# Inverse roots of the tokens' stage computed for two turns together with normalise one turn later, and the first expert's weights and last rows prepared inside the router's last part

## Chip, cores, metric

One core of one Trainium2 chip (TensorE, VectorE, ScalarE, GpSimd, SyncE) runs one program for the whole computation. The metric is the device time of one execution in microseconds (us). Start times below count from the beginning of the profiled span.

## What is computed

The input is x of shape (128, 125, 256), float32. Cut to what matters, with B = 128 examples, T = 126 tokens:

```python
# tokens: causal convolution of 32 taps along the tokens, then two 256 x 256 projections
s = conv(pad(x), decay_w);  h = (s @ Wv.T + bv * sum(decay_w)) @ Wo.T + bo        # (128, 126, 256)
# states: long convolution of the normalised h, a kernel K per channel from 32 modes
xt = layernorm(h);  h = h + causal_conv(xt, K) + xt * D
# router and experts: two hidden layers of 1024, softmax over 8 experts, best two, 19 slots
x2 = layernorm(h)
p = softmax(relu(relu(x2 @ rW1 + rb1) @ rW2 + rb2) @ rW3 + rb3);  top2, e = top_k(p, 2)
eout[e, b, slot] = relu(x2[token] @ eW1[e] + eb1[e]) @ eW2[e] + eb2[e]
out = h + sum over the kept choices of top2 * eout
```

`layernorm` is (h - mean) / sqrt(var + 1e-5) over the 256 channels.

## The kernel before, in words

Four stages run one after the other, and every engine has to reach the end of a stage before the next begins: tokens (`phase_tokens`), states (`phase_states`), router (`phase_router`), experts (`phase_experts`). Float32 products are made from a high and a low part of each operand (`matmul3`, lines 91 to 95: three matmuls for one product); the low part is the value less its high part, made by a subtraction.

**Tokens.** The 128 examples are 64 pairs (units); a turn is 4 units, so there are 16 turns. In turn i TensorE does the convolution of turn i (L598, into `ps_s`) and then the projection of turn i-1 (L607 and `matmul3`, into `ps_h`). ScalarE copies the convolution to `s_hi` (L428; it waits for the projection of the unit four earlier, which read that buffer), then copies the projection of turn i-1 to `h1`, which is `xn` (L437), and between these copies normalises the examples of turn i-2 in place (L418, eight activations, two for each unit). VectorE makes `s_lo` of turn i (L539), then for turn i-1 the statistics (L547, L551), then the chain of the inverse roots: `rstd_steps` (L112 to L120, 11 steps, each waiting for the one before) and `shift` (L557). TensorE's convolution of the next turn needs `s_lo` of this one (`ps_s` is free then). SyncE stores `h1` (L287) and loads `x_in` of the next turn (L262), in one queue: the loads of turn i+1 wait for the convolution of turn i, the stores of turn i-1 for the copies. The middle turns are loops on TensorE, ScalarE, VectorE and SyncE. Between its turns 1 and 2 VectorE computes `modes()`, and GpSimd, once that is ready (L332), makes the kernel table `kern`: 8 times three products of 1024 elements (L368 to L370), four halving sums (L373) and one more (L376), each step waiting for the last. It stores the table (L384) and loads the first rows of the states' stage (L136), one after every second unit of convolution.

**Router.** 32 groups of 4 examples. In group g TensorE runs both hidden layers, and between their tiles the routing of group g-1: `logits`, `transpose_logits`, `positions`, `gather`. GpSimd makes the middle and low parts of the second layer's output (`low_parts`, L1017 and L1019), for which `logits` waits. After the last group, `after()` on each engine does the routing of group 31 with nothing between. SyncE loads the first expert's `w1_raw` and `w2_raw` (L970, L971) and its rows of groups 0 to 30 during the last group (L978), stores the rows and the meta of group 31 (L927, L930), waits until the rows have landed, and loads the last 76 rows of expert 0 back (L981).

**Experts.** 8 experts with 5 tiles of up to 4 slots (512 columns); the first tile starts when ScalarE has made the high parts of `w1` (L1666) and of `x` (L1669) and VectorE their low parts (L1748, L1752). ScalarE then copies the biases `b1` (L1671, turned by TensorE at L1763) and makes the high part of `w2` (L1672), VectorE its low part (L1756). From the second tile on GpSimd makes the parts of `x` (L1636, L1642) and the next expert's weights.

Of the kernel before, what the change touches and what calls it, by code (L numbers as in the profile page):

```python
# [13 lines left out]
P = 128  # L14
# [7 lines left out]
E = 8  # L22
# [116 lines left out]
def phase_tokens(nc, A, scratch, xn, hankel):  # L139
# [3 lines left out]
    with ExitStack() as ctx:  # L143
# [36 lines left out]
        mv = sb("mv", [T, 2 * STEP, 2])  # L180
        var = sb("var", [T, 2 * STEP])
        rstd = sb("rstd", [T, 2 * STEP])
        newton = sb("newton", [T, 2 * STEP])
        shift = sb("shift", [T, 2 * STEP])
# [207 lines left out]
        def _(act):  # L392
# [19 lines left out]
            def normalise(i, k):  # L412
                if k == 0:
                    wait_apart(act, norm_ready, i + 1, passed_act)
                for j in range(2):
                    n = 2 * k + j
                    b = xn[:, :, bass.ds(2 * (i * STEP + k) + j, 1), :].rearrange("p q o c -> p q (o c)")
                    act.activation(b, b, ACT.Identity, bias=shift[:, n:n + 1], scale=rstd[:, n:n + 1])\  # L418
                       .then_inc(norm_done, 1)

            def turn(i, conv=True, proj=True, norm=True):
                if conv:
# [6 lines left out]
                for k in range(STEP + 1):  # L429
                    if norm and k < STEP:  # L430


                        wait_apart(act, h1_stored[k], 16 * (i - 1), passed_act)
                    if proj and k < STEP:
                        v = (i - 1) * STEP + k
                        wait_apart(act, proj_done, v + 1, passed_act)
                        act.copy(h1[:, :, bass.ds(2 * v, 2), :], ps_h[k][0:T, :].rearrange("p (b q c) -> p q b c", b=2, q=NQ))\  # L437
# [5 lines left out]
            turn(0, proj=False, norm=False)  # L443
# [3 lines left out]
            turn(1, norm=False)  # L447
            with act.Fori(2, TURNS) as i:
                turn(i)
            turn(TURNS, conv=False)  # L450
            turn(TURNS + 1, conv=False, proj=False)

        @block.vector
        def _(dve):
# [79 lines left out]
            def turn(i, conv=True, proj=True):  # L534
                if conv:
# [5 lines left out]
                if proj:  # L541
                    for k in range(STEP):
                        v = (i - 1) * STEP + k
                        wait_apart(dve, h1_ready, v + 1, passed_dve)
                        for j in range(2):
                            b = h1[:, :, bass.ds(2 * v + j, 1), :].rearrange("p q o c -> p q (o c)")
                            dve.bn_stats(stats[:, 2 * k + j, :], b).then_inc(stats_done, 1)  # L547
                    v = (i - 1) * STEP
                    wait_apart(dve, stats_done, 2 * (v + STEP), passed_dve)
# [7 lines left out]
                    dve.scalar_tensor_tensor(shift[:], mv[:, :, 0], -1.0, rstd[:], ALU.mult, ALU.mult)\  # L557
                       .then_inc(norm_ready, 1)


            turn(0, proj=False)
# [3 lines left out]
            with dve.Fori(2, TURNS) as i:  # L565
                turn(i)
            turn(TURNS, conv=False)
# [1318 lines left out]
```

## Time and profile before

| what | value |
|---|---|
| median of 3 runs (lowest to highest) | 3134.23 us (3133.54 to 3142.02) |
| the profiled execution | 3142.58 us, of which the span is 3140.8 |
| busy: TensorE, VectorE, ScalarE, GpSimd | 3011.7, 2101.9, 1050.8, 1230.0 us |
| tokens' stage | 0 to about 250 us |
| states' stage | 250 to about 334 us |
| router | to 2270.8 us |
| experts | 2270.8 to 3140.8 us |

TensorE is busy 96% of the span. Over 332.0 to 2270.8 us it is busy for 1903.8 of 1938.8 us, over 2290.0 to 3140.8 for 836.5 of 850.8, but over 0 to 252 for 192.0 of 252 at a mean granted clock of 0.87. A row of the timeline has the start, the length, engine, line, operation, the tiles and in brackets the idle time of the engine before it with what ended it. In rows of windows the first number is the length of the stretch, then busy time and instructions of TensorE's matmuls and weight loads, VectorE, ScalarE and GpSimd, the granted clock (1.00 is 2.4 GHz, 0.50 is 1.2 GHz), the busy share of the DMA engines, and GB/s.

### The profile page before, as it was taken

Reading aid. Unit: us, or ns where it says so; the run is one execution under the profiler, and the core shown is the slowest. Engines: PE = TensorE matmul, PEld = TensorE weight load, DVE = VectorE, ACT = ScalarE, POOL = GpSimd, SP = SyncE. Lnnn points to the kernel's source line nnn. Section 1 sums busy time; section 2 is a strip of 40 time slices with the busy share of each in tenths; the row PEclk is TensorE's granted clock in tenths of the full one; section 3 lists DMA queues with packets and bytes.
Section 4 is the critical chain, followed back from the end, with each engine's and each line's share of the span. In section 5 each row is a group of like instructions: output and inputs, shape, how many; then the busy total and the mean of one; then the engine's idle time right before and its main releaser. Section 6 shows DMA issues by size and latency. Waiting matters only on the chain. (4 is left out here: it accounts for less than half of the span.)

```text
span 3140.8 us, 49137 instructions
## 1 busy us (share of the span) xinstructions
PE 3011.7 (96%) x15899; PEld 2520.4 (80%) x15899; DVE 2101.9 (67%) x4436; ACT 1050.8 (33%) x1932; POOL 1230.0 (39%) x1039
## 2 busy tenths in 40 slices
PE   7887799999999999999999999999699999999998
PEld 6886688888888888888888888888578888888887
DVE  6878656556656656656656656656387788778875
ACT  3565333233233233233233233233233333233322
POOL 3931132222322322322222222222267667766755
PEclk8898899999999999999999999999899999999999
DMA  4467611221221221221221221220223331343232
GB/s 128 139 176 209 213 56 43 68 58 42 64 62 42 62 64 42 62 64 42 62 64 42 62 64 42 62 64 29 79 41 82 86 87 23 84 88 82 24 60 33
DMA packets 272399, 227.28 MB, mean 72 GB/s; under 512 B 86856, under 2 KB 260386, under 8 KB 268242
## 3 DMA queue, kind: packets, MB, share of 16 engines
q1 hardware_dynamic: 246204, 191.23, 20.8%
q0 software_dynamic: 24336, 34.68, 6.9%
q8 instruction: 51, 0.84, 0.1%
q10 hardware_dynamic: 1766, 0.20, 0.0%
q14 instruction: 42, 0.34, 0.0%
HBM read 117.66 MB, written 108.40 MB: 72 GB/s over the span
## 5 line engine op out<-in xcount | busy, mean ns | idle before, releaser
L93 PE MATMUL ps_m<-a_hi,w_hi 128*128 128x512 f32 x2048 | 806.0, 394 | 0.0
L95 PE MATMUL ps_m<-a_hi,w_lo 128*128 128x512 f32 x2048 | 797.6, 389 | 0.0
L94 PE MATMUL ps_m<-a_lo,w_hi 128*128 128x512 f32 x2048 | 797.1, 389 | 0.0
L1054 ACT ACTIVATE relu<-ps_m,rb 128x512 f32<-128x512 f32 x512 | 352.6, 689 | 1188.0 <-PE ps_m L95 1187.3
L1017 POOL CAST a_part<-a_rest 128x512 bf16<-128x512 f32 x256 | 193.7, 757 | 1356.0 <-DVE a_rest L1187 1356.0
L95 PEld LDWEIGHTS ps_m<-a_hi,w_lo 128*128 128x128 f32 x2048 | 384.4, 188 | 80.8
L93 PEld LDWEIGHTS ps_m<-a_hi,w_hi 128*128 128x128 f32 x2048 | 384.6, 188 | 79.2
L94 PEld LDWEIGHTS ps_m<-a_lo,w_hi 128*128 128x128 f32 x2048 | 384.7, 188 | 77.3
L1184 DVE CAST a_part<-relu 128x512 bf16<-128x512 f32 x256 | 109.3, 427 | 485.1 <-ACT relu L1054 483.4
L1796 PE MATMUL ps_o<-d_w,d_a_hi 128*128 128x512 f32 x1216 | 429.5, 397 | 0.0
L1693 ACT ACTIVATE d_relu<-ps_d,d_b 128x512 f32<-128x512 f32 (+1 forms) x320 | 208.8, 665 | 559.4 <-PE ps_d L95 534.8
L1798 PE MATMUL ps_o<-d_w,d_a_lo 128*128 128x256 f32 x1216 | 341.3, 281 | 0.0
L1019 POOL TENSOR_TENSOR a_part<-a_rest,a_part 128x512 bf16<-128x512 f32 x256 | 325.5, 1271 | 20.5
L1711 DVE TENSOR_TENSOR d_a_lo<-d_relu,d_a_hi 128x512 fp32r<-128x512 f32 (+1 forms) x320 | 321.9, 1006 | 11.0
L1796 PEld LDWEIGHTS ps_o<-d_w,d_a_hi 128*128 128x128 f32 x1216 | 228.5, 188 | 54.7
L1709 DVE CAST d_a_hi<-d_relu 128x512 fp32r<-128x512 f32 (+1 forms) x320 | 228.9, 715 | 61.1 <-ACT d_relu L1693 60.0
L93 PE MATMUL ps_d<-d_x_hi,d_w_hi 128*128 128x512 f32 (+1 forms) x640 | 245.3, 383 | 9.3 <-ACT d_relu L1693 5.0
L95 PE MATMUL ps_d<-d_x_hi,d_w_lo 128*128 128x512 f32 (+1 forms) x640 | 243.6, 381 | 0.0
L94 PE MATMUL ps_d<-d_x_lo,d_w_hi 128*128 128x512 f32 (+1 forms) x640 | 243.5, 380 | 0.0
L1798 PEld LDWEIGHTS ps_o<-d_w,d_a_lo 128*128 128x128 f32 x1216 | 229.9, 189 | 1.3
L1179 DVE TENSOR_TENSOR a_lo<-relu,a_hi 128x512 fp32r<-128x512 f32 x256 | 202.9, 793 | 8.8
L93 PE MATMUL ps_m<-xT_hi,w_hi 128*128 128x512 f32 x512 | 204.7, 400 | 2.6 <-DVE xT_lo L1166 2.6
(271 smaller groups left out, 4581.7 us busy)
## 6 DMA issues: line engine op xcount, KB each, us to landing
rows_scratch<-rows SPq DMA_DIRECT2D x32, 608.0 KB, 6.0
d_rows<-rows_scratch SPq DMA_DIRECT2D x7, 2432.0 KB, 8.7
w_raw<-in_L_ffn_eW SPq DMA_DIRECT2D x16, 1024.0 KB, 11.3
h_scratch<-xn SPq DMA_DIRECT2D x64, 252.0 KB
result<-c_h SPq DMA_DIRECT2D x32, 504.0 KB
turned_scratch<-c_h SPq DMA_DIRECT2D x31, 512.0 KB, 2.6
xT_raw<-turned_scratch SPq DMA_DIRECT2D x124, 128.0 KB, 2.8
c_h<-h_scratch SPq DMA_DIRECT2D x31, 504.0 KB
```

The source lines that it names most:

```text
L93: pe.matmul(out, w_hi, x_hi, start=start, stop=False)
L94: pe.matmul(out, w_hi, x_lo, start=False, stop=False)
L95: return pe.matmul(out, w_lo, x_hi, start=False, stop=stop)
L1017: pool.tensor_copy(a2_part[1][:, t], rest).then_inc(a2_mid_ready, 1)
L1019: pool.tensor_tensor(a2_part[2][:, t], rest, a2_part[1][:, t], ALU.subtract).then_inc(a2_low_ready, 1)
L1054: act.activation(relu[:, t % RELU], ps_m[t % MM][:, 0:GW], ACT.Relu, bias=bias[:, t:t + 1]).then_inc(relu_done, 1)
L1179: dve.tensor_tensor(a1_lo[:, t], relu[:, t % RELU], a1_hi[:, t].bitcast(F32), ALU.subtract)\
L1693: act.activation(relu[:, t % RELU, 0:n], ps_m[t % MM][:, 0:n], ACT.Relu, bias=b1[:, bass.ds(e * HC + t, 1)]).then_inc(relu_done, 1)
L1709: dve.tensor_copy(a_hi[s][:, t, 0:n], relu[:, t % RELU, 0:n]).then_inc(hi_ready, 1)
L1711: dve.tensor_tensor(a_lo[s][:, t, 0:n], relu[:, t % RELU, 0:n], a_hi[s][:, t, 0:n].bitcast(F32), ALU.subtract).then_inc(lo_ready, 1)
L1796: pe.matmul(ps_o[r][:, 0:2 * C], a_hi[s][:, k, rows_at], w2[q][:, k].rearrange("p h c -> p (h c)"), start=(k == 0), stop=(k == HC - 1))
L1798: last = pe.matmul(ps_o[r][:, 0:C], a_lo[s][:, k, rows_at], w2_hi[q][:, k], start=False, stop=(k == HC - 1), skip_group_check=True)
```

## The change

In the tokens' stage the turns 0 to 13 form seven pairs, and 14 and 15 stand alone: nine chains in the place of sixteen, on up to 16 columns instead of 8, two sets of `rstd` and `shift`. VectorE runs a pair's chain after the second turn's statistics. ScalarE normalises turn i-3 instead of i-2 in turn i, and turns 14 and 15 at the end, after the stores of all four slots. Its loop and VectorE's are written out; TensorE's and SyncE's stay.

At the end of the router ScalarE waits for the first expert's weights and the rows of groups 0 to 30 (`first_in`), makes the high parts of `w1` and `w2` ahead of `copy_logT`, and copies the biases behind it; VectorE makes the three low parts ahead of `choose`, and at the end copies the last 76 rows of expert 0 on chip from `rows` to `d["rows"]`. TensorE turns the biases ahead of the last `logits`; they are loaded early in the router. The last store of rows and meta moves into the experts' stage, where SyncE waits for both before its loads, and VectorE before it writes the first tile's last part.

```diff
+        together = [(i, i + 1) for i in range(0, TURNS - 2, 2)] + [(TURNS - 2,), (TURNS - 1,)]
+        def place_of(i):
+            g = next(n for n, turns in enumerate(together) if i in turns)
+            return g, 2 * STEP * (i - together[g][0])
@@ tokens, ScalarE
             def normalise(i, k):
+                g, at = place_of(i)
                 if k == 0:
-                    wait_apart(act, norm_ready, i + 1, passed_act)
+                    act.wait_ge(norm_ready, g + 1)
...
-                    if norm and k < STEP:
-                        wait_apart(act, h1_stored[k], 16 * (i - 1), passed_act)
-                    if proj and k < STEP:
+                    if i >= 3 and k < STEP:
+                        act.wait_ge(h1_stored[k], 16 * (i - 1))
+                    if 0 < i <= TURNS and k < STEP:
...
-                    if norm and k > 0:
-                        normalise(i - 2, k - 1)
+                    if 3 <= i <= TURNS and k > 0:
+                        normalise(i - 3, k - 1)
...
-            with act.Fori(2, TURNS) as i:
+            for i in range(1, TURNS + 1):
                 turn(i)
-            turn(TURNS, conv=False)
-            turn(TURNS + 1, conv=False, proj=False)
+            for i in (TURNS - 2, TURNS - 1):
+                for k in range(STEP):
+                    act.wait_ge(h1_stored[k], 16 * TURNS)
+                    normalise(i, k)
@@ tokens, VectorE
                     for n in range(2 * STEP):
-                        dve.bn_aggr(mv[:, n, :], stats[:, n, :]).then_inc(aggr_done, 1)
-                    dve.wait_ge(aggr_done, 2 * (v + STEP))
-                    wait(dve, norm_done, 2 * v)
-                    ch = Chain(dve, rstd_chain, (i - 1) * RSTD_STEPS)
-                    rstd_steps(ch, dve, mv[:, :, 1], var[:], rstd[:], newton[:])
+                        dve.bn_aggr(mv[:, at + n, :], stats[:, n, :]).then_inc(aggr_done, 1)
+                    if i - 1 == together[gr][-1]:
+                        dve.wait_ge(aggr_done, 2 * STEP * i)
+                        if gr >= 2:
+                            dve.wait_ge(norm_done, 2 * STEP * (together[gr - 2][-1] + 1))
+                        ch = Chain(dve, rstd_chain, gr * RSTD_STEPS)
+                        n = slice(0, at + 2 * STEP)
+                        rstd_steps(ch, dve, mv[:, n, 1], var[:, n], rstd[gr % 2][:, n], newton[:, n])
@@ router, SyncE
+            sp.dma_start(d["b1_rows"], A["L0_ffn_eb1"].rearrange("e (k p) -> (e k) p", p=P)).then_inc(d["b1_in"], 16)
             move_turned(1)
...
-            store_rows(NG - 1)
-            sp.wait_ge(rows_stored, 16 * NG)
-            load_rows(slice((B - GB) * CAP, B * CAP)).then_inc(d["first_rows_in"], 16)
             sp.wait_ge(d["first_in"], 48)
-            sp.wait_ge(meta_stored, 16 * NG)
+            sp.wait_ge(meta_stored, 16 * (NG - 1))
@@ router, ScalarE, after()
+                act.wait_ge(d["first_in"], 48)
+                for c in range(CC):
+                    act.copy(d["w1_hi"][0][:, c], d["w1_raw"][:, c]).then_inc(d["first_hi"], 1)
+                act.copy(d["w2"][0][:, :, 0], d["w2_raw"][:]).then_inc(d["first_hi"], 1)
                 copy_logT(NG - 1)
+                act.wait_ge(d["b1_done"], 1)
+                act.copy(d["b1"], ps_m[0][:, 0:E * HC]).then_inc(d["b1_ready"], 1)
@@ router, VectorE, after()
+                for c in range(CC):
+                    dve.wait_ge(d["first_hi"], c + 1)
+                    ins = dve.tensor_tensor(d["w1_lo"][0][:, c], d["w1_raw"][:, c], d["w1_hi"][0][:, c].bitcast(F32), ALU.subtract)
+                ins.then_inc(d["w_ready"], 1)
+                dve.wait_ge(d["first_hi"], CC + 1)
+                dve.tensor_tensor(d["w2"][0][:, :, 1], d["w2_raw"][:], d["w2"][0][:, :, 0].bitcast(F32), ALU.subtract)\
+                   .then_inc(d["w_ready"], 1)
                 choose(NG - 1)
...
+                for c in range(CC):
+                    dve.wait_ge(rows_copied, PIECES * (NG - 1) + GB * (c + 1))
+                    dve.tensor_copy(d["rows"][:, c, (B - GB) * CAP:], rows[:, c, 0].rearrange("p b s -> p (b s)"))\
+                       .then_inc(d["first_rows"], 1)
@@ router, TensorE, after()
+                pe.wait_ge(d["b1_in"], 16)
+                pe.wait_ge(relu_done, (NG - 1) * TILES + NT + NT - MM + 1)
+                pe.transpose(ps_m[0][:, 0:E * HC], d["b1_rows"], w["ident"][0:E * HC, 0:E * HC]).then_inc(d["b1_done"], 1)
                 logits(NG - 1)
@@ experts
+            sp.dma_start(rows_dram[:, :, at:B * CAP], d["last_rows"][:].rearrange("p c e b s -> p (c e) (b s)"))\
+              .then_inc(rows_stored, 16)
+            sp.dma_start(meta_dram[(B - GB) * 32:B * 32, :], d["last_meta"][:]).then_inc(meta_stored, 16)
+            sp.wait_ge(rows_stored, 16 * NG)
+            sp.wait_ge(meta_stored, 16 * NG)
...
-            for c in range(CC):
-                act.copy(w1_hi[0][:, c], w1_raw[:, c]).then_inc(first_hi, 1)
-            act.wait_ge(first_rows_in, 16)
+            act.wait_ge(d["first_rows"], CC)
...
-            act.wait_ge(b1_done, 1)
-            act.copy(b1[:], ps_m[0][:, 0:E * HC]).then_inc(b1_ready, 1)
-            act.copy(w2_hi[0], w2_raw[:]).then_inc(first_hi, 1)
...
+                    if isinstance(e, int) and e == 0 and j == 0 and t == HC - 1:
+                        dve.wait_ge(rows_stored, 16 * NG)
```

## Rows read from the trace of the kernel before

**Rows 1.** Timeline of TensorE, tokens' stage: start, us, engine, line, operation, [idle before].
```profile
53.57 6.37 PE L598 MATMUL ps_s<-conv,x_in 125*128 125x126 f32 x32 [7.32 <-DVE s_lo L539]
...
91.40 3.73 PE L598 MATMUL ps_s<-conv,x_in 125*128 125x126 f32 x32
...
107.39 6.75 PE L598 MATMUL ps_s<-conv,x_in 125*128 125x126 f32 x32 [5.65 <-DVE s_lo L539]
...
120.58 3.73 PE L598 MATMUL ps_s<-conv,x_in 125*128 125x126 f32 x32
...
182.28 6.84 PE L598 MATMUL ps_s<-conv,x_in 125*128 125x126 f32 x32 [3.21 <-DVE s_lo L539]
```

**Rows 2.** Waits of TensorE up to 262 us: us in total, times, longest.
```profile
PE ps_s L598 <- DVE s_lo L539: 30.6, 6, 7.3
...
PE ps_s L598 <- DMA x_in<-in_x: 2.6, 2, 1.6
```

**Rows 3.** Timeline of VectorE: first and last instruction of three inverse root chains.
```profile
40.87 0.17 DVE L115 TENSOR_SCALAR var<-mv 126x8 f32<-126x8 f32 x1
...
43.09 0.17 DVE L557 SCALAR_TENSOR_TENSOR shift<-mv,rstd 126x8 f32<-126x8 f32 x1
...
98.22 2.33 DVE L115 TENSOR_SCALAR var<-mv 126x8 f32<-126x8 f32 x1 [0.29 <-ACT xn L418]
...
106.16 0.17 DVE L557 SCALAR_TENSOR_TENSOR shift<-mv,rstd 126x8 f32<-126x8 f32 x1
...
171.17 0.17 DVE L115 TENSOR_SCALAR var<-mv 126x8 f32<-126x8 f32 x1
...
181.05 0.31 DVE L557 SCALAR_TENSOR_TENSOR shift<-mv,rstd 126x8 f32<-126x8 f32 x1
```

**Rows 4.** Timeline of GpSimd beside the second of these chains.
```profile
98.12 2.40 POOL L369 TENSOR_TENSOR prod<-ui,vi 128x1024 f32<-128x1024 f32 x1
...
106.51 2.35 POOL L368 TENSOR_TENSOR prod<-ur,vr 128x1024 f32<-128x1024 f32 x1
```

**Rows 5.** Timeline of ScalarE and GpSimd at the end of the tokens' stage.
```profile
238.47 1.09 ACT L418 ACTIVATE xn<-xn,shift,rstd 126x256 f32<-126x256 f32 x2 [1.58 <-DVE shift L557]
...
246.07 4.04 ACT L418 ACTIVATE xn<-xn,shift,rstd 126x256 f32<-126x256 f32 x8 [2.60 <-DVE shift L557]
...
250.38 3.50 POOL L671 MEMSET toep<- 62x512 f32 x4 [26.60 <-POOLq L143]
```

**Rows 6.** Timeline of ScalarE, router's last part and experts' start.
```profile
2250.30 0.59 ACT L1059 COPY logT<-ps_x 128x512 f32<-128x512 f32 x1 [6.05 <-PE ps_x L1356]
...
2263.37 0.38 ACT L1073 COPY meta<-ps_x 128x152 f32<-128x152 f32 x1
2270.83 1.99 ACT L1666 CAST d_w_hi<-w_raw 128x1024 fp32r<-128x1024 f32 x2 [7.08 <-PEq L747]
2272.73 2.29 ACT L1669 CAST d_x_hi<-d_rows 128x512 fp32r<-128x512 f32 x2
```

**Rows 7.** Timeline of SyncE there: DMA issues.
```profile
2264.20 1.20 SPq L930 DMA_DIRECT2D meta_scratch<-meta  x1
```

**Rows 8.** Timeline of TensorE there.
```profile
2247.50 2.75 PE L1356 MATMUL ps_x<-a_part,w 128*32 128x512 bf16 x24 [3.98 <-POOL a_part L1019]
...
2276.52 0.77 PE L93 MATMUL ps_d<-d_x_hi,d_w_hi 128*128 128x512 f32 x1 [3.27 <-DVE d_x_lo L1752]
```

**Rows 9.** Timelines of VectorE, then GpSimd, where the two overlap.
```profile
2229.03 1.22 DVE L1197 TENSOR_TENSOR x_part<-x_rest,x_part 126x1024 bf16<-126x1024 f32 x1
...
2276.96 2.85 DVE L1756 TENSOR_TENSOR d_w<-w_raw,d_w 128x2048 fp32r<-128x2048 f32 x1 [0.55 <-ACT d_w L1672]
...
2229.28 1.44 POOL L1017 CAST a_part<-a_rest 128x512 bf16<-128x512 f32 x1 [5.58 <-DVE a_rest L1187]
...
2246.29 1.15 POOL L1019 TENSOR_TENSOR a_part<-a_rest,a_part 128x512 bf16<-128x512 f32 x1
```

**Rows 10.** Busy time by engine, granted clock, DMA share, GB/s in a stretch.
```profile
2240.00:2245.00 5.00, 3.52 (x16) 2.59 (x14) 0.69 (x2) 0.69 (x1) 1.77 (x2) 1.00 0.19 77
```

More of the change, by code:

```diff
@@ L179, in phase_tokens @@
         stats = sb("stats", [T, 2 * STEP, 6])
[L180 to L184, printed above, removed]
+        mv = sb("mv", [T, 4 * STEP, 2])
+        var = sb("var", [T, 4 * STEP])
+        rstd = [sb(f"rstd{n}", [T, 4 * STEP]) for n in range(2)]
+        newton = sb("newton", [T, 4 * STEP])
+        shift = [sb(f"shift{n}", [T, 4 * STEP]) for n in range(2)]
+        together = [(i, i + 1) for i in range(0, TURNS - 2, 2)] + [(TURNS - 2,), (TURNS - 1,)]
+        def place_of(i):
+            g = next(n for n, turns in enumerate(together) if i in turns)
+            return g, 2 * STEP * (i - together[g][0])
         far_space = ExitStack()
@@ L532, in modes, with turn @@
                 dve.tensor_scalar(m["ci"], m["ci"], 2.0, None, ALU.mult).then_inc(modes_ready, 1)
-            def turn(i, conv=True, proj=True):
-                if conv:
+            def turn(i):
+                if i < TURNS:
                     for k in range(STEP):
@@ L564, in _ @@
             modes()
-            with dve.Fori(2, TURNS) as i:
+            for i in range(2, TURNS + 1):
                 turn(i)
-            turn(TURNS, conv=False)
         @block.tensor
@@ L856, in phase_router @@
         rows_copied = sem("rows_copied")
-        rows_stored = sem("rows_stored")
+        rows_stored = d["rows_stored"]
         meta_chain = sem("meta_chain")
@@ L1439, in expert_buffers @@
         "b2": sb("d_b2", [P, 2, C]),
-        "b1_rows": sb("b1_rows", [E * HC, P]),
-        "b1": sb("d_b1", [P, E * HC]),
+        "room": sb("d_room", [E * HC, P]),
+        "room2": sb("d_room2", [P, E * HC]),
         "x_lo": [sb(f"d_x_lo{q}", [P, CC, n], F32R) for q in range(2)],
@@ L1747, in _ @@
                 dve.wait_ge(first_hi, c + 1)
-                ins = dve.tensor_tensor(w1_lo[0][:, c], w1_raw[:, c], w1_hi[0][:, c].bitcast(F32), ALU.subtract)
-            ins.then_inc(w_ready, 1)
-            for c in range(CC):
-                dve.wait_ge(first_hi, CC + c + 1)
                 ins = dve.tensor_tensor(x_lo[0][:, c].rearrange("p (s b) -> p s b", s=SPT), first_tile(c),
@@ L1754, in _ @@
             ins.then_inc(x_ready, 1)
-            dve.wait_ge(first_hi, 2 * CC + 1)
-            dve.tensor_tensor(w2_lo[0], w2_raw[:], w2_hi[0].bitcast(F32), ALU.subtract).then_inc(w_ready, 1)
             in_turns(dve, turn)
@@ L1761, in _ @@
         def _(pe):
-            pe.wait_ge(b1_in, 16)
-            pe.transpose(ps_m[0][:, 0:E * HC], b1_rows[:], w["ident"][0:E * HC, 0:E * HC]).then_inc(b1_done, 1)
-            pe.wait_ge(b1_ready, 1)
+            pe.wait_ge(d["b1_ready"], 1)
             def layer1(e, j, q):
@@ L1859, in build @@
             d = expert_buffers(nc, space)
-        d |= {n: ctx.enter_context(nc.semaphore(f"d_{n}")) for n in ("first_in", "first_rows_in")}
+        d |= {"b1_rows": spare[0:E * HC, 0:P], "b1": spare[:, P:P + E * HC]}
+        d |= {n: ctx.enter_context(nc.semaphore(f"d_{n}")) for n in ("first_in", "first_rows", "first_hi", "w_ready", "b1_in", "b1_done", "b1_ready",
+                                                                  "rows_stored", "meta_stored")}
         phase_router(nc, A, scratch, w, raw, raw2_in, xn, y_stored, h1_first, h1_first_in, small["raw3"], small_in, filled, result, d)
```

56 lines of the change are left out of this document (27 added, 29 removed).

## The prediction, before any run of the changed kernel

> **What bounds the kernel now.** I read the windows by stage first (the table above): router and experts are TensorE's own work at 96 to 98%, so only two places can give time, the tokens' stage and the seam between router and experts. Then TensorE's timeline in the tokens' stage. A turn without a wait lasts from 91.40 to 101.74 us, which is the next start 107.39 less its idle 5.65: 10.3 us [rows 1]. The wait is for `s_lo`: 30.6 us over six waits; `x_in` adds 2.6 in two [rows 2]. A convolution after such a wait takes 6.4 to 6.8 us where one without takes 3.7: TensorE comes back at 1.2 GHz, and the whole turn takes 13.2 us (107.39 to 120.58) [rows 1]. `s_lo` is late because VectorE is still in its chain. Where GpSimd does nothing a chain takes 2.4 us (40.87 to 43.26). Six chains start between 98 and 172 us, beside GpSimd's products; the first takes 8.1 us and the last 10.2 [rows 3], the others 7.2, 9.6, 6.3 and 7.3; their mean is 8.1. GpSimd's pieces last up to 2.4 us, and its round of eight ends where the next begins, at 106.51 [rows 4]: a blocked step ends with a piece, the next passes at once, the one after is blocked again. At the seam TensorE stands from the last `gather` to 2276.52 [rows 7, 8], while the last rows go out to memory and come back.
>
> **Tokens, step by step.** Call C(i) the start of TensorE's convolution of turn i: C3 = 53.57, C6 = 91.40, C7 = 107.39, C8 = 120.58, C12 = 182.28 [rows 1]. Before, two kinds alternate. In a turn that was on time the chain begins 6.8 us after C (98.22 less 91.40) and convolution resumes 1.1 us after its end (107.39 less 106.33), so 7.9 + 8.1 = 16.0 us. The next turn, at the lower clock, takes 13.2, and its own chain is hidden: VectorE found all copies done and started early. A pair costs 6.8 + D + 1.1 + 13.2 = 21.1 + D, D being only the first chain.
> After, the same sum stands for each pair in which the chain runs, and the chain taken away is mostly the hidden one. So I count no "half of the stalls". What is gained:
> (1) The chain of turn 0 stands ahead of `modes()`, on the path that ends in C3 (idle 7.32): 2.4 us [rows 1, 3], and GpSimd starts and ends its table 2.3 us earlier. C3 = 51.3.
> (2) Turn 3 has no chain and turn 4's falls on GpSimd's short pieces; I price it at 3.4, between 2.4 and 8.1, nearer to the quiet one. C4 = 51.3 + 13.2 = 64.5, C5 = 74.8, C6 = 74.8 + 6.8 + 3.4 + 1.1 = 86.1, C7 = 96.4. Before, C7 was 107.39: 11 us by here.
> (3) Chains of turns 6, 8, 10: C13 = 96.4 + 3 x 21.1 + (D6 + D8 + D10) = 159.7 + the sum. Before, C13 = 182.28 + 13.2 = 195.5. At the mean the sum is 24.3 and C13 = 184.0: 11.5 us gained. At the shortest chain (6.3) it is 18.9, gain 17; at 10.2 it is 30.6, gain 5. Which pieces a chain meets depends on its start in GpSimd's 10.8 us round; my three starts fall on different parts of it, so I take the mean. Turn 12's chain starts after GpSimd's end.
> (4) Turns 13 to 15 are held by `x_in` and by TensorE, and keep their length.
> (5) The end. Eight more activations stand behind the last copies, 4.04 us. ScalarE today waits 1.58 and 2.60 us for the last two `shift` [rows 5]; both waits go, since what is normalised meanwhile has had its roots for two turns. 4.2 against 4.0: nothing. The new wait on all stores has nothing queued behind it but these normalises, and the loop's last store has landed before 249 us today, for the fourth of the eight goes through without a gap. Bounds 0 to 4.
> Costs of nothing: the chain on 16 columns instead of 8 (a step is 0.17 us and its length is nearly all fixed; at most 12 steps by 0.03), the loops written out, which take 0.3 us of issue per late turn away.
> Tokens: 11.5 us, from 5 to 17.
>
> **The seam.** Before: ScalarE's meta copy ends at 2263.75, its first instruction of the experts' stage is at 2270.83, and TensorE's first matmul follows 1.9 + 3.8 us later at 2276.52 [rows 6, 8]; of this 3.79 is from the high part of `x` (2272.73) on. After, with the rows copied on chip (two copies of 76 columns, 0.2 us each, the second behind the last rows copy and beside the meta copy), the stage can end at 2263.75 plus 0.3 for the hand-over (250.11 to 250.38 at the end of the tokens' stage [rows 5]): ScalarE makes the high part of `x` at 2264.1 and TensorE starts at 2267.9. That is 8.6 us earlier. Stores of rows and meta, issued at 2263.6 and 2264.20 today [rows 7] with all landed by 2270.8, now run beside the first tile; VectorE's wait for them stands at the eighth part of that tile, 13 us after TensorE's start, behind 5 us of need. SyncE's loads for expert 1 wait behind them and leave about 2273, in place of 2280, where they had waited for the low part of `w2`.
> What moves into the router's tail: ScalarE is free from its last relu, 2244.25, to 2250.30 (idle 6.05) [rows 6]; 1.99 for `w1` and as much for `w2` end at 2248.2. `first_in` has landed: the DMA share of 2240 to 2245 is 0.19, one us of traffic [rows 10]. The biases' copy and transpose lie in idle time. VectorE has 1.22 twice (by the 1.22 us of a subtraction of 1024 elements) and up to 2.85 for `w2` [rows 9]. But `logits` (2247.50) waits for GpSimd's last cast and subtraction [rows 8], and the two exclude each other: the cast beside VectorE's subtraction of 2229.03 took 1.44 us and ended 0.5 after it [rows 9]. In turns: `w1_lo` 2245.5 to 2246.7, cast to 2247.3, `w1_lo` to 2248.5, GpSimd's subtraction 1.15 to 2249.7, `w2_lo` to 2252.1. `logits` starts at 2249.7, 2.2 us late; `choose`, which also waits for 2.2 us more, finds VectorE free. Bounds: 0.8, if GpSimd yields once and is let through twice, and 4.6, if VectorE's three go first.
> Here the Trainium skill speaks against the change ("SBUF — State Buffer", "Who interferes with whom"): an operation of VectorE with two SBUF inputs and a GpSimd operation that reads SBUF share a port, and the one that starts second is blocked to the end of the first. By the row, the trace agrees (1.44 us); by the rule alone each of the three subtractions could stand ahead of GpSimd's work, which is the upper bound.
> Seam: 8.6 - 2.2 = 6.4 us, from 4 to 8.
>
> **Sum.** 11.5 + 6.4 = 18 us (17.9). The profiled execution took 3142.6, 8.4 above the median; from it 3124.7, from the median 3134.2 - 17.9 = 3116.3. One of the three timed runs was also near 3142, so a median of few runs can move by that, and the range has to allow it.
>
> **Rivals.**
> A. The long pieces and the port: D6 + D8 + D10 near 30.6 and `logits` 4.6 us late, 5 + 4 = 9 us: 3125. For it: the last chain took 10.2 [rows 3]; against: four of six took under 8.2.
> B. `x_in` takes over in the turns that have no chain: in turns 14 and 15 the load arrived 2.6 us late in all [rows 2]. If each of five such turns is 1.3 late, 6.5 of the 11.5 go: 3123. Against: there the first loads of the states' stage ran beside them.
> C. The pairs help more, since fewer late turns also mean fewer at 1.2 GHz: each of three late turns that stays under the wait that lowers the clock gives 2.9 more: 3107. Against: the expected waits are 4 to 6 us, and after 3.21 the convolution took 6.84 [rows 1].
> D. Slower: two engines' turns written out have to be fetched. The place is the tokens' stage, 13 turns; in the straight-line code before 53 us steps follow each other at 0.2 us (the chain of 40.87, 12 steps in 2.4) [rows 3], so I price it at nothing. If each turn paid X on the path, 1.4 us would cancel the 18, and 2.1 makes it slower by 0.3%; at 2.5 the time is 3149.
> E. The seam doesn't shorten, because the hand-over waits for the stores after all: 3125, less 0 to 2.2 more lost.
>
> **Chances.** Forecast 0.66, A 0.10, B 0.09, C 0.07, D 0.04, E 0.04. The forecast's own bounds (5 to 17 and 4 to 8) give 3109 to 3125; with C and A or B and the spread of runs the range is 3105 to 3127. About 0.3% (9.4 us, below 3124.8) is what a measurement can tell. Most of the forecast, C and B lie below it, part of A and E too: faster 0.84, same 0.12, slower 0.04.
>
> **What would show it.** Chains of VectorE in turns 6, 8, 10 at 6.3 to 10.2 us, three or four waits of TensorE for `s_lo` of 4 to 6 us and none in the odd turns up to 5; C3 at 51.3, C13 at 178 to 190, the tokens' stage ending near 238.5. The first expert matmul near 26.6 us after the end of the router's hidden layers, in place of 33.0 (from 2247.50 less 3.98 to 2276.52), with GpSimd's last cast and subtraction ending 2.2 us later against the last relu. The forecast is wrong if C7 has not moved by about 11, if TensorE waits for `x_in` between 70 and 110 us, or if ScalarE's first weights copy waits for `first_in`.

## The result, and the profile after

The changed kernel takes 3113.39 us (median of 4 runs, 3112.01 to 3114.82), the kernel before beside it 3135.22 (3133.54 to 3142.02): ratio 0.9927, 95% interval 0.9915 to 0.9939, so 22 us or 0.7% faster. The profiled execution took 3112.01 us, its span 3110.2; the one of before had a span of 3140.8. These two are 30.6 us apart, more than the medians, because the profiled execution of before was one of the long ones.

The table cuts each span at three places that can be read in every trace: the first `toep` copy of VectorE (end of the tokens' stage), the start of the last `logits` less its idle time (end of the router's hidden layers), and the first expert matmul. The seam lies between the last two, the experts between the third and the end of the span. "Chains" is how many inverse root chains the tokens' stage has.

| kernel | chains | span | tokens end | states and router | `logits` idle | seam | experts |
|---|---|---|---|---|---|---|---|
| before | 16 | 3140.8 | 250.41 | 1993.11 | 3.98 | 33.00 | 864.28 |
| before, second profile | 16 | 3135.1 | 243.99 | 1993.87 | 3.97 | 33.01 | 864.23 |
| after | 9 | 3110.2 | 232.43 | 1993.50 | 5.45 | 26.45 | 857.82 |
| after, second profile | 9 | 3112.9 | 236.34 | 1992.45 | 5.45 | 25.64 | 858.47 |

The 30.6 us are 18.0 in the tokens' stage, 6.55 in the seam, 6.46 in the experts, less 0.4 in between. The second profiles, 22.2 us apart, are the fairer pair: 7.65, 7.37, 5.76 and 1.4. The tokens' stage is what differs from run to run of one code, by 4 to 6 us; the seam differs by 0.8, the experts by 0.7.

Where TensorE waited up to 262 us (answering rows 2):

```profile
PE ps_s L603 <- DVE s_lo L544: 17.3, 4, 5.9
...
PE ps_s L603 <- DMA x_in<-in_x: 5.1, 3, 4.2
```

The convolutions of TensorE (answering rows 1), turns 3, 7, 8, 9, 10, 12, 13, 14 and 15:

```profile
50.60 5.46 PE L603 MATMUL ps_s<-conv,x_in 125*128 125x126 f32 x32 [4.69 <-DVE s_lo L544]
...
93.49 3.96 PE L603 MATMUL ps_s<-conv,x_in 125*128 125x126 f32 x32
...
106.75 3.84 PE L603 MATMUL ps_s<-conv,x_in 125*128 125x126 f32 x32 [2.70 <-DVE s_lo L544]
...
117.02 3.73 PE L603 MATMUL ps_s<-conv,x_in 125*128 125x126 f32 x32
...
133.28 6.75 PE L603 MATMUL ps_s<-conv,x_in 125*128 125x126 f32 x32 [5.91 <-DVE s_lo L544]
...
160.75 6.67 PE L603 MATMUL ps_s<-conv,x_in 125*128 125x126 f32 x32 [3.96 <-DVE s_lo L544]
...
173.85 3.73 PE L603 MATMUL ps_s<-conv,x_in 125*128 125x126 f32 x32
...
184.80 4.21 PE L603 MATMUL ps_s<-conv,x_in 125*128 125x126 f32 x32 [0.61 <-DMA x_in<-in_x]
...
199.81 5.49 PE L603 MATMUL ps_s<-conv,x_in 125*128 125x126 f32 x32 [4.20 <-DMA x_in<-in_x]
```

Six waits of 30.6 us for `s_lo` became four of 17.3, before turns 3, 8, 10 and 12; turns 4 to 7, 9, 11 and 13 have none. Turn 7 starts 13.9 us earlier than before, turn 13 starts at 173.85 where it had started at 195.5. Behind that `x_in` is late: 0.61 at turn 14 and 4.20 at turn 15.

The chain in VectorE's turn 6, which serves turns 4 and 5 and stands behind C7 (answering rows 3; two of its twelve steps and the last), and GpSimd's pieces beside it:

```profile
100.38 1.15 DVE L118 TENSOR_TENSOR newton<-rstd 126x16 f32<-126x16 f32 x1
101.56 0.17 DVE L119 SCALAR_TENSOR_TENSOR newton<-newton,var 126x16 f32<-126x16 f32 x1
...
103.91 2.19 DVE L564 SCALAR_TENSOR_TENSOR shift<-mv,rstd 126x16 f32<-126x16 f32 x1
```
```profile
100.18 3.13 POOL L379 TENSOR_TENSOR prod<-prod 128x512 f32<-128x512 f32 x4
...
103.71 2.36 POOL L374 TENSOR_TENSOR prod<-ur,vr 128x1024 f32<-128x1024 f32 x1
```

`shift`, a 126x16 operation that takes 0.17 us elsewhere, takes 2.19: it starts behind the product of 103.71 and ends 0.03 us after it. The chains of turns 6, 8 and 10 take 6.4, 9.4 and 7.4 us (from 99.72, 123.25 and 152.69 on); the other six fall on short pieces or on none and take 2.4 to 3.0.

The seam (answering rows 6, 8 and 9): TensorE, then GpSimd, then VectorE.

```profile
2231.38 2.75 PE L1378 MATMUL ps_x<-a_part,w 128*32 128x512 bf16 x24 [5.45 <-POOL a_part L1022]
2234.82 1.87 PE L1386 MATMUL ps_r<-fold,logT 128*128 128x8 f32 x8 [0.69 <-ACT logT L1062]
...
2252.38 0.77 PE L93 MATMUL ps_d<-d_x_hi,d_w_hi 128*128 128x512 f32 x1 [5.80 <-DVE d_x_lo L1772]
```
```profile
2227.80 1.43 POOL L1020 CAST a_part<-a_rest 128x512 bf16<-128x512 f32 x1 [3.59 <-DVE a_rest L1197]
2229.31 2.01 POOL L1022 TENSOR_TENSOR a_part<-a_rest,a_part 128x512 bf16<-128x512 f32 x1
```
```profile
2227.55 2.76 DVE L1322 TENSOR_TENSOR d_w_lo<-w_raw,d_w_hi 128x1024 fp32r<-128x1024 f32 x2
2230.23 3.24 DVE L1325 TENSOR_TENSOR d_w<-w_raw,d_w 128x2048 fp32r<-128x2048 f32 x1
```

The `logits` stand 5.45 us instead of 3.98, since GpSimd's cast and subtraction take 1.43 and 2.01 us between VectorE's subtractions. The first expert matmul comes 26.45 us after the end of the hidden layers instead of 33.0.

Inside the experts: the waits of TensorE from 0.2 us before the first expert matmul, the first fence of before up to 30 us behind it, the second of after up to 100 us behind it.

```profile
PE ps_d L93 <- ACT d_relu L1693: 4.8, 3, 2.3
PE ps_d L93 <- DVE d_x_lo L1752: 3.3, 1, 3.3
```
```profile
PE ps_d L93 <- DVE d_x_lo L1772: 5.8, 1, 5.8
PE ps_d L93 <- ACT d_relu L1715: 0.8, 1, 0.8
```

Before, TensorE stood 4.8 us for `d_relu` in the first expert; after, only 0.8.

### The profile page after: what moved, and what is told of

The parts are those of the page before. It is cut to its first block and busy times, and to the rows that moved or that the text cites. A ratio compares the mean times of both kernels' runs of the same rounds, so it can differ in the third digit from the quotient of the medians.

```text
span 3110.2 us, 48178 instructions
## 1 busy us (share of the span) xinstructions
PE 3003.9 (97%) x15899; PEld 2514.8 (81%) x15899; DVE 2066.0 (66%) x4354; ACT 1050.1 (34%) x1932; POOL 1228.8 (40%) x1039
## 5 line engine op out<-in xcount | busy, mean ns | idle before, releaser
L1715 ACT ACTIVATE d_relu<-ps_d,spare 128x512 f32<-128x512 f32 (+1 forms) x320 | 208.4, 665 | 551.6 <-PE ps_d L95 526.9
## 6 DMA issues: line engine op xcount, KB each, us to landing
w_raw<-in_L_ffn_eW SPq DMA_DIRECT2D x16, 1024.0 KB, 11.1
```

Of the source, the lines that this page charges most:

```text
L1715: act.activation(relu[:, t % RELU, 0:n], ps_m[t % MM][:, 0:n], ACT.Relu, bias=b1[:, bass.ds(e * HC + t, 1)]).then_inc(relu_done, 1)
```

## The experiments

**1. The kernel before again, and its loops written out.** The first is the kernel before under another name. The second has one edit, on ScalarE and on VectorE:

```diff
-            with act.Fori(2, TURNS) as i:
+            for i in range(2, TURNS):
...
-            with dve.Fori(2, TURNS) as i:
+            for i in range(2, TURNS):
```

> The kernel before, unchanged, profiled once more, because its first profiled execution (3142.6 us) lies 8.4 above the median. If what differs is where GpSimd's pieces fall on VectorE's chains, a profile near 3134 has the tokens' stage ending near 242 in place of 250 and all other stages within 1 us. If it is something else (the experts' start, where VectorE and GpSimd block each other), the tokens' stage ends near 250 and the experts' stage is some 8 us shorter.

> The kernel before with only the loops of ScalarE and VectorE in the tokens' stage written out. My theory: 0.3 us of issue for each of at most six late turns, 1 to 3 us less than before and no more (ratio 0.999 to 1.000). The rival, that writing the loops out brings a good part of the tokens' 18 us: 5 us or more (ratio below 0.9985). The other rival, that written-out turns cost fetches: slower.

Before again: ratio 0.9994 (0.9981 to 1.0008). In its profile turn 7's convolution starts at 106.76 and turn 8's at 120.11, within 0.7 us of rows 1, but turn 13 follows at 187.38 where the first profile had 195.5, and the stage ends at 243.99. Written out: 0.9990 (0.9981 to 1.0000), stage end 243.26, waits for `s_lo` 28.7 us. So writing the loops out costs nothing and saves at most a few us, and the first profile of before has a tokens' stage 6 to 7 us longer than these two. Such long executions are not rare: of the 30 of the kernel before that were timed beside these, 14 took more than 3141 us. Of the ten with the loops written out none did (3134.16 to 3136.21); why is not shown.

**2. Each half alone.** "Tokens only" is the changed kernel with router and experts as before; "seam only" is the kernel of the written out loops with the changed router and experts.

> The kernel before with the whole change of the tokens' stage and nothing of the seam. My theory (chains off the path and fewer convolutions at 1.2 GHz): the stage ends near 232 as in the changed kernel, 10 to 18 us less than before by the clock of the runs, and the experts' stage is as long as before (864 us from its first matmul). The rival, that the experts' 6.5 us come from the time at which they start: 858 here too.

> The changed kernel with the tokens' stage of before, its two loops written out as in unrolled_only. My theory: the seam gives 6.5 us and the experts' start 6.4, because the low part of the second weights no longer stands beside GpSimd's first pieces: from the end of the hidden layers to the first expert matmul 26.5 us in place of 33.0, and the experts' stage 858 in place of 864; 12 to 14 us less than before. The rival, that only the seam counts: 6 to 7 us.

Tokens only: 0.9967 (0.9955 to 0.9980), about 10 us. Seam only: 0.9959 (0.9945 to 0.9973), about 13 us. The product is 0.9926, and the whole change gave 0.9927: the halves add up. By the cuts:

| kernel | tokens end | `logits` idle | seam | experts |
|---|---|---|---|---|
| loops written out | 243.26 | 3.97 | 33.47 | 864.21 |
| tokens only | 233.38 | 3.97 | 32.95 | 864.69 |
| seam only | 241.94 | 5.46 | 25.64 | 857.95 |

The 6.3 us of the experts (864.21 less 857.95) belong to the seam's edits: with the tokens' part alone the experts start almost 18 us earlier than in the first profile of before and take as long as ever. `x_in` in tokens only (waits of TensorE up to 262 us):

```profile
PE ps_s L603 <- DVE s_lo L544: 15.5, 4, 4.7
PE ps_s L603 <- DMA x_in<-in_x: 7.5, 2, 7.0
```

The last turn, reached earlier, stands 7.0 us for its load, against 1.6 at most before [rows 2].

**3. GpSimd's table left out.** In both kernels the steps of the table are dropped, and nothing else:

```diff
-                    ch.step(pool.tensor_tensor(prod[:], u_of(ur), v_of(vr), ALU.mult))
-                    ch.step(pool.tensor_tensor(prod2[:], u_of(ui), v_of(vi), ALU.mult))
-                    ch.step(pool.tensor_tensor(prod[:], prod[:], prod2[:], ALU.subtract))
...
```

> The kernel before, with GpSimd's products of the table in the tokens' stage left out (so the states' stage runs on a table that isn't filled; every instruction outside GpSimd's stays and the time of the stage can be read). Theory: the chains of VectorE behind the inverse root cost 6.3 to 10.2 us only beside GpSimd's pieces; alone each takes 2.4 us, so the waits for s_lo (30 us in the kernel before) fall to nothing, or to under 3 us in all, and what is left is TensorE's own 10.3 to 11.9 us per turn and x's loads: the tokens' stage ends some 30 to 40 us earlier. Rival: the chain is long because of its own turn-around; then the waits stay near 30 us.

> The changed kernel with the same products left out. Theory: with chains of 2.4 us neither kernel waits for s_lo, so that the tokens' part of the change is worth nothing: the stage's end lies within 3 us of the other kernel's without products. Rival: half as many chains are worth time on VectorE itself; then it is 5 or more us earlier than the other.

One execution of each. Before without products: 3112.57 us, its tokens' stage ends at 221.94. After without products: 3094.49 us, 213.68. The first `toep` copy of each:

```profile
221.94 1.02 DVE L674 COPY toep<-rows_in 64x1008 f32<-64x1008 f32 x1 [4.46 <-PEq L143]
```
```profile
213.68 1.02 DVE L679 COPY toep<-rows_in 64x1008 f32<-64x1008 f32 x1 [5.68 <-PEq L143]
```

All chains from turn 5 on take 2.4 to 2.6 us in either. The chain of turn 5 in the first of them (first and last step):

```profile
97.34 0.17 DVE L115 TENSOR_SCALAR var<-mv 126x8 f32<-126x8 f32 x1 [0.29 <-ACT xn L397]
...
99.56 0.17 DVE L536 SCALAR_TENSOR_TENSOR shift<-mv,rstd 126x8 f32<-126x8 f32 x1
```

The same chain took 8.1 us beside the products [rows 3]. So the length is GpSimd's doing, not the chain's own, and the products cost the stage 22 us in before (243.99 less 221.94, the second profile) and 18.8 to 22.7 in after (232.43 and 236.34 less 213.68). My expectations missed, though: before without products gained 22 to 28.5 us and not 30 to 40, with 11.1 us of waits for `s_lo` left (7.3 before turn 3, 3.8 before turn 5), and the two stage ends are 8.3 us apart and not within 3. Two convolutions of before without products, and the chain of its turn 3 (first and last step), say where:

```profile
52.77 5.32 PE L577 MATMUL ps_s<-conv,x_in 125*128 125x126 f32 x32 [7.27 <-DVE s_lo L518]
...
78.64 5.46 PE L577 MATMUL ps_s<-conv,x_in 125*128 125x126 f32 x32 [3.79 <-DVE s_lo L518]
```
```profile
71.33 1.11 DVE L115 TENSOR_SCALAR var<-mv 126x8 f32<-126x8 f32 x1 [0.28 <-ACT xn L397]
...
77.39 0.17 DVE L536 SCALAR_TENSOR_TENSOR shift<-mv,rstd 126x8 f32<-126x8 f32 x1
```

Turn 3 starts at 52.77 against 50.68 (the first chain ahead of `modes()`, 2.1 us), and turn 5 at 78.64 against 74.17: before, turn 3 has a chain, and it meets GpSimd's pieces of 1.29 us that make `vr` and `vi` ahead of the table; it takes 6.2 us and TensorE stands 3.79. In the changed kernel that chain is gone, and turn 5 doesn't wait. At turn 6 the two are 5.8 us apart (90.53 and 84.73), at turn 13 6.5 (166.27 and 159.73), at the end 8.3. That much needs no table. With the table, the means over the profiles (four of the old tokens' stage, five of the new) are 14.2 us apart at turn 13 (189.6 and 175.4) and 9.1 at the end. So the chains taken away from beside the table are worth some 7.6 us at turn 13, and the last turns give nearly all of it back: less than 1 us is left at the end, which one profile of each kernel without products can't tell from nothing.

**4. The table shifted by half a round.** The changed kernel with two more products ahead of the table:

```diff
+            for _ in range(2):
+                ch.step(pool.tensor_tensor(prod2[:], ur[:, 0, 0:AH, :].rearrange("p a (o n) -> p a o n", o=1).to_broadcast((P, AH, NB, NM)),
+                                           vr[:, 0, :, :].rearrange("p (o b) n -> p o b n", o=1).to_broadcast((P, AH, NB, NM)), ALU.mult))
```

> The changed kernel with two more products of 2.4 us on GpSimd ahead of its table (their results are written over), which shifts GpSimd's rounds by about half a round against the turns. Theory: what a chain loses hangs on which of GpSimd's pieces it meets; the sum of the chains' delays behind turns 6 to 13 was 23.2 us in the changed kernel and comes out between 17 and 31 here, so that the tokens' stage moves by up to 8 us either way with no work added on TensorE's path. Rival: the meeting is locked to the turns, and the delays come out the same within 2 us.

One execution: 3117.63 us, the stage ends at 237.99. The chains of turns 6, 8 and 10 take 7.8, 9.2 and 6.4 us, 23.4 in all, and a fourth, turn 12's, now falls on the end of the table (4.8 instead of 2.5, TensorE waits 1.33). This is the rival's answer for the sum: in eight profiles of kernels with nine chains and the table the three take 21.7 to 24.6 us together, so the sum over three chains hardly depends on where the table's pieces fall. One shift was tried. What makes the stage longer here stands at turn 15:

```profile
204.41 5.76 PE L606 MATMUL ps_s<-conv,x_in 125*128 125x126 f32 x26 [8.91 <-DMA x_in<-in_x]
```

The table is done 5 us later, so six of the states' first loads are issued from 188.46 on, beside the last load of `x_in` (from 190.05 on). In the changed kernel the first five had gone out at 185.00, ahead of it (191.18).

**5. Those first loads held back.** The changed kernel, GpSimd's loads of `rows_in` behind the last convolution:

```diff
             for s in range(HANKEL_SLOTS):
-                pool.wait_ge(conv_done, PAIRS - 2 * (HANKEL_SLOTS - s) + 2)
+                pool.wait_ge(conv_done, PAIRS)
```

> The changed kernel with the first loads of the states' stage (5 of GpSimd's of some 3.5 us each from 185 us on, beside the tokens' last loads of x) held until the last convolution is done. Theory: they crowd the x loads on which TensorE stood 4.2 us at C15; without them that idle time is under 1 us and the tokens' stage is 3 to 5 us shorter, while the states' stage starts at its first copy without a wait, as the loads have the projection's time to land. Rival: the x loads are bound by their own queue; then C15 keeps 4 us. Second rival: the rows now come later than the copies that want them, which gives 1 to 3 us back at the states' stage's start.

3113.42 us, ratio 0.9921 (0.9904 to 0.9939) against 0.9925 of the changed kernel timed again (8): no difference. Half of the theory held. `x_in` costs 1.4 us in five waits instead of 5.1, and turn 15 starts at 195.29 instead of 199.81. But the stage ends at 232.03 against 232.43. Its rows, ScalarE and then TensorE:

```profile
215.46 0.58 ACT L442 COPY xn<-ps_h 126x512 f32<-126x512 f32 x1 [5.74 <-DMA h_scratch<-xn]
```
```profile
216.19 0.76 PE L612 MATMUL ps_h<-bias,sel 126*126 126x512 f32 x1 [4.09 <-ACT xn L442]
```

The eight loads now start together at 199.62 beside the stores of `h1`; the store of a slot is late, ScalarE waits 5.74 us for the slot, and TensorE 4.09 us for ScalarE. The wait only changed its name.

**6. The subtraction of `w2` back in the experts.** The changed kernel, with both parts of the first `w2` made where they were before (ScalarE's rounding behind the high part of `x`, VectorE's subtraction behind the low part):

```diff
@@ router
-                act.copy(d["w2"][0][:, :, 0], d["w2_raw"][:]).then_inc(d["first_hi"], 1)
-                dve.tensor_tensor(d["w2"][0][:, :, 1], d["w2_raw"][:], d["w2"][0][:, :, 0].bitcast(F32), ALU.subtract)
@@ experts
+            act.copy(w2_hi[0], w2_raw[:]).then_inc(first_hi, 1)
+            dve.tensor_tensor(w2_lo[0], w2_raw[:], w2_hi[0].bitcast(F32), ALU.subtract).then_inc(w_ready, 1)
```

> The changed kernel with one thing put back: both parts of the first expert's w2 are made where they were before, ScalarE's rounding behind x_hi and VectorE's subtraction behind x_lo. Theory: the 6.4 us that the experts gained (864.3 to 857.8 us from the first expert's matmul) come from this subtraction alone, because behind x_lo it stands beside GpSimd's pieces of the first tiles, so that GpSimd's next w1_lo of 4.9 us meets VectorE at its tile 5 and not at its tile 7. Then the experts take 863 to 865 us again, TensorE waits for ScalarE's d_relu around 5 us in the first expert, the logits' idle time falls from 5.45 to between 4.0 and 4.8 us, and the sum is 5 to 7 us longer than the changed kernel (ratio against before near 0.995). Rival: the gain comes from the rows and weights that the seam prepares early (GpSimd freed of w1_lo's place); then the experts stay at 857.8 and the sum is 0 to 1 us shorter than the changed kernel.

3116.07 us, ratio 0.9929 (0.9911 to 0.9946); as a whole it can't be told from the changed kernel. By the cuts, experts 860.36, seam 26.41, `logits` idle 5.45. So only 2 to 2.5 of the 6.4 us come from the place of this subtraction, and it has no part in the late `logits`: both expectations for its size missed. The rows show one mechanism with two inputs. VectorE, then GpSimd, in this kernel, whose first expert matmul is at 2257.44:

```profile
2257.98 2.77 DVE L1773 TENSOR_TENSOR d_w<-w_raw,d_w 128x2048 fp32r<-128x2048 f32 x1 [0.64 <-ACT d_w L1692]
...
2272.21 4.83 DVE L1730 CAST d_a_hi<-d_relu 128x512 fp32r<-128x512 f32 x1
```
```profile
2257.41 4.39 POOL L1659 CAST d_x_hi<-d_rows 128x512 fp32r<-128x512 f32 x2 [20.98 <-DVE d_x_lo L1769]
...
2271.82 4.93 POOL L1622 TENSOR_TENSOR d_w_lo<-w_raw,d_w_hi 128x2048 fp32r<-128x2048 f32 x1
```

GpSimd's casts take 4.39 us beside the subtraction and 2.32 without it (at 2252.35 in the changed kernel), its next pieces move back, and they delay VectorE's first tiles. Then GpSimd makes the second expert's `w1_lo` in one piece of 4.9 us, and VectorE's tile of that moment takes 4.83. The same pair in before (first matmul at 2276.52), GpSimd then VectorE:

```profile
2289.83 4.93 POOL L1599 TENSOR_TENSOR d_w_lo<-w_raw,d_w_hi 128x2048 fp32r<-128x2048 f32 x1
```
```profile
2290.22 4.83 DVE L1709 CAST d_a_hi<-d_relu 128x512 fp32r<-128x512 f32 x1
```

The tile so hit is VectorE's sixth in before, the seventh here and the eighth in the changed kernel (2267.12), and the waits of TensorE for `d_relu` are 4.8, 2.3 and 0.8 us. Those of this kernel:

```profile
PE ps_d L93 <- DVE d_x_lo L1769: 5.8, 1, 5.8
PE ps_d L93 <- ACT d_relu L1712: 2.3, 2, 1.6
```

The other input is when GpSimd's piece starts, counted from the first expert matmul: 13.31 us in before, 14.38 here, 14.36 in after, because SyncE's load of that weight is issued 3.32, 4.10 and 3.94 us behind it; in the changed kernel it stands behind the wait for the last stores. Stops also cost clock. Two stretches of before, then the one here that answers to the first:

```profile
2296.52:2306.52 10.00, 5.17 (x18) 3.50 (x18) 9.93 (x6) 2.06 (x3) 9.84 (x5) 0.92 0.01 2
2306.52:2316.52 10.00, 10.00 (x53) 8.58 (x52) 9.69 (x18) 2.76 (x4) 1.76 (x1) 0.91 0.00 0
```
```profile
2277.44:2287.44 10.00, 7.67 (x37) 5.82 (x36) 9.90 (x7) 1.37 (x2) 9.84 (x6) 1.00 0.00 0
```

Over 20 us at 0.915 of the clock 1.7 us are lost, and none here or in after. 2.5 us less idle time and 1.7 of clock are 4.2, near the 3.9 between before and this kernel. That it was the later load, and nothing else in the seam, is read from these rows; no run isolates it.

**7. `w1_lo` and `w2_lo` out of the router's way.** VectorE waits for the router's own low parts before the first, and the second stands behind the routing's numbers:

```diff
+                dve.wait_ge(a2_low_ready, NG * NT)
                 for c in range(CC):
                     dve.wait_ge(d["first_hi"], c + 1)
...
-                dve.wait_ge(d["first_hi"], CC + 1)
-                dve.tensor_tensor(d["w2"][0][:, :, 1], d["w2_raw"][:], d["w2"][0][:, :, 0].bitcast(F32), ALU.subtract)\
-                   .then_inc(d["w_ready"], 1)
                 choose(NG - 1)
...
+                dve.wait_ge(d["first_hi"], CC + 1)
+                dve.tensor_tensor(d["w2"][0][:, :, 1], d["w2_raw"][:], d["w2"][0][:, :, 0].bitcast(F32), ALU.subtract)\
+                   .then_inc(d["w_ready"], 1)
```

> The changed kernel with VectorE's two subtractions for the first expert moved out of the router's way: w1_lo waits until the router's own low parts are made, and w2_lo stands behind the routing's numbers instead of ahead of them. Theory: the logits' 5.45 us of idle time is the cost of VectorE's and GpSimd's pieces excluding each other; with VectorE out of the way it is 3.97 as before the change, the seam is 1.3 to 1.5 us shorter (near 25.0) and the experts stay at 857.8. Rival: GpSimd's two pieces take 1.43 and 2.01 us by themselves, then the idle time stays near 5.4 and nothing changes; second rival: the moved subtractions meet the first tiles' work and the experts go back toward 864.

3112.72 us, ratio 0.9920 (0.9904 to 0.9936). GpSimd, and `logits`:

```profile
2233.11 0.61 POOL L1020 CAST a_part<-a_rest 128x512 bf16<-128x512 f32 x1 [3.58 <-DVE a_rest L1197]
2233.80 1.16 POOL L1022 TENSOR_TENSOR a_part<-a_rest,a_part 128x512 bf16<-128x512 f32 x1
```
```profile
2235.01 2.75 PE L1379 MATMUL ps_x<-a_part,w 128*32 128x512 bf16 x24 [3.77 <-POOL a_part L1022]
```

0.61 and 1.16 instead of 1.43 and 2.01: the 1.67 us are contention with VectorE's two subtractions of `w1`, and all of it comes back. The seam is 23.95 us, 1.69 less than 25.64 of the second profile, and the experts stay at 858.31. The whole is not shorter by as much here: the tokens' stage of this profile ended at 238.35.

**8. Edits 5 and 7 together, and the changed kernel again.**

> The last two edits together, as a candidate for the best version. If both theories hold: 4 to 6 us shorter than the changed kernel, near 3108 us, ratio near 0.991. If only the subtractions' place matters: 1.4 us shorter, near 3112. If both rivals hold: the changed kernel's 3113.4 within 1 us.

> The changed kernel as it stands, beside the others on this chip: 3113.4 us within 2 us, ratio 0.993 against before; seam near 26.5 us and experts near 857.8 us. It tells by how much two runs of one kernel differ in the tokens' stage: 1 to 3 us are expected.

Both: 3110.83 us (5 runs, 3107.35 to 3113.22), ratio 0.9911 (0.9897 to 0.9926), between the two expectations of 3108 and 3112. The changed kernel again: 3113.58 us (3111.39 to 3117.21), 0.9925 (0.9907 to 0.9943); its tokens' stage is 3.9 us longer than in the first profile, where 1 to 3 were expected. The 1.7 us of the seam are seen in the trace (24.77 with the slow `fold` matmuls of point 5 in the next section, so 1.68 less than 26.45); that the kernel as a whole is faster than the changed one isn't settled, as the intervals overlap.

## Why the prediction was right, and where not

Forecast 3116.3 (3105 to 3127), measured 3113.4. Three terms, each the difference of two means over the profiles that share the code (four of the old, five of the new): tokens' end 244.9 and 235.8, so 9.1 us against 11.5; seam 33.1 and 26.1, so 7.0 against 6.4; experts 864.4 and 858.2, so 6.1 against nothing. The sum is 22.2 against 17.9, and the ratio says 22.9. That the time came within 3 us is in part luck: the 6.1 us of the experts were not in the sum, and the tokens' term, 2.4 too high, hid some of them.

1. **C3 to C7.** 50.60 against 51.3, C5 72.68 against 74.8, C7 93.49 against 96.4. Right in its parts. Experiment 3 shows how much of it needs no table: 5.8 us at turn 6 and 6.7 at turn 7 (101.57 and 94.91), of the 13.9 by which turn 7 came earlier here (12.2 in the second profiles). The late turn 3 took 11.9 us, not 13.2, for its convolution was 5.46 and not 6.4, and turn 4's chain (2.8 against 3.4) was hidden altogether.
2. **The chains beside the table.** Chains of 6.4, 9.4 and 7.4, sum 23.2 against 24.3, and after turn 3 TensorE waits for `s_lo` only at turns 8, 10 and 12, as forecast. In before, the reading that a late turn hides its own chain held at turns 8 and 10 only: TensorE stood 3.21 us ahead of turn 12, behind a late turn 11, and in the second profile 0.68, 2.52 and 2.73 ahead of turns 8, 10 and 11. C13 was 173.85 and not 184.0. Of these 10 us, C7 brings 2.9 (93.49 against 96.4), the pair of turn 7 saves 4.0, the other two 1.1 each, the chains 1.1. The pair was mis-sized: the chain starts 6.2 us after C and not 6.8, convolution resumes 0.65 after it and not 1.1 (0.65 as well with the loops alone written out, from 105.51 to 106.16), and turn 8 cost 10.3 and not 13.2, since after a stand of 2.70 us its convolution took 3.84. This last is rival C for one turn of three; in the second profile, with a wait of 3.7, it didn't happen, and C13 was 176.2.
3. **The base.** C13 before was 195.5 in the profile that I built on and 187.4 in its second profile. The difference of the second profiles is 11.2, near the forecast's 11.5, and the absolute time was 10 us too late. But the means of experiment 3 put 14.2 us at turn 13 and 9.1 at the end of the stage: the 11.5 lies between a gain that was larger and a loss behind it that was priced at nothing (point 4). The prediction knew that this execution was 8.4 us long, and took it off the sum; that it lies in this stage (the two profiles of before differ by 6.4 us here and by 5.7 in all), it didn't know.
4. **`x_in`.** "Turns 13 to 15 keep their length" was wrong: the waits for `x_in` rose from 2.6 to 5.1 us, and in the means of the same profiles from 3.4 to 6.9, nearly all of it at turns 14 and 15. This is rival B at another place than I had put it: not in the turns without a chain (0.3 us in all before turn 14), but where GpSimd's first loads stand in the same 10 us. It is most of why 11.2 us at turn 13 are 7.65 at the end of the stage, and 14.2 in the means 9.1. Experiment 5 shows that these loads cause it, and that holding them only hands the wait to the stores.
5. **The seam.** The chain of events was as written: rows copied on chip, hand-over 0.34 us behind the meta copy (forecast 0.3), the high part of `x` at once, TensorE 3.60 us later (3.8). The order of the five pieces was the one written out: `w1_lo`, cast, `w1_lo`, subtraction, `w2_lo`. Their cost was 1.47 us and not 2.2. The `fold` matmuls behind it take 1.06 us in some profiles, before among them, and 1.87 in others; that is the 25.64 or 26.45 of the table.
6. **The experts.** This is the step that was missing. I followed the moved subtraction of `w2` to the router, where I priced it, and not to the place that it left: there it had held GpSimd's first pieces, and by them VectorE's lead in the first expert. The rows for it (the 2.85 us of rows 9, beside which GpSimd's casts took 4.39) were used only for the price at the new place. Experiment 6 gives 2 to 2.5 us to it, and leaves 3.9, which by the rows and no run of its own go to the later load of the second expert's weights, which the prediction named ("loads for expert 1 wait behind them") without asking what GpSimd would meet then.
7. **No loss from written out loops.** Rival D priced it as nothing at 0.04; 0.9990 for the loops alone.

The Trainium skill ("SBUF — State Buffer", "Who interferes with whom") says that of an operation of VectorE with two SBUF inputs and one of GpSimd that reads SBUF, the later one is blocked for the whole of the earlier. By that rule, the trace agrees at both places shown here: 1.16 us become 2.01 beside VectorE's subtraction, and `shift` takes 2.19 us with GpSimd's product of 2.36. As the upper bound of 4.6 us for the seam it was too much: once each engine waits for the other they take turns, and the last subtraction of VectorE waited for GpSimd.

## What to carry to other kernels

Of work that is moved, price both places: what it does to the new one, and what was waiting for that port or queue at the old one. Count the short dependent steps that lie beside another engine's long pieces, for steps pass and are held up in turn (12 steps, 2.4 us in all when alone, cost 6 to 10), and the average over three such chains was a good forecast. When a stage is sped up, look at the load that was just in time in its last turns, for it can take back what fewer chains gave (7.6 us at turn 13 here, less than 1 at the end), and at a second profile of the kernel before, ahead of building a sum on one.

## What the runs showed that was not expected

- The idle time just ahead doesn't decide alone which of the two clocks TensorE is granted. Two turns of the second profile of before, where the shorter wait is followed by the slower convolution:

```profile
79.22 3.84 PE L598 MATMUL ps_s<-conv,x_in 125*128 125x126 f32 x32 [3.58 <-DVE s_lo L539]
...
163.31 6.79 PE L598 MATMUL ps_s<-conv,x_in 125*128 125x126 f32 x32 [2.73 <-DVE s_lo L539]
```

  The granted clock is 1.00 over 79.22 to 83.00 and 0.53 over 163.31 to 170.00. What the prediction called the wait that lowers the clock (rival C) is no fixed length here.
- A stage that waits for chains of this kind takes times 6 us apart in runs of one code (232.43 to 238.35 in five profiles of the unchanged tokens' stage with nine chains), while each later part repeats within 2 us.
- GpSimd's eight first loads of the states' stage cost TensorE about 4 us at either of the two places tried in the last three turns: on `x_in` (4.20), or on the stores of `h1` (4.09).
